# Own places for every piece of a stage in each engine's order, in a two-block transformer with attention, recurrence and experts

**Profiler page.** How to read it: one execution, slowest core, us unless ns; L and a number is a source line. 1 busy time by engine, 2 the same in 40 slices (tenths; PEclk the granted TensorE clock), 3 DMA queues, 4 the chain that set the end, 5 groups by cost and what they waited for, 6 DMA issues and landing times.

```text
span 5530.0 us, 81297 instructions
## 1 busy us (share of the span) xinstructions
PE 4300.2 (78%) x25352; PEld 2458.1 (44%) x25352; DVE 2989.3 (54%) x5283; ACT 2322.0 (42%) x5098; POOL 1843.1 (33%) x2098
## 2 busy tenths in 40 slices
PE   4878777877777887778777787777859999999950
PEld 2444434443444443444444344434435666666630
DVE  4466666666666666766556666666552222222224
ACT  3654444444545444444445454444412333333320
POOL 1344444444444444444434344444430000000026
PEclk9888888888988888988889888888979999999975
DMA  9100000000000000000000000000004222222249
GB/s 292 30 28 20 22 23 21 20 24 25 20 21 28 21 22 23 20 21 28 21 21 20 24 24 21 24 21 20 20 24 133 67 72 84 84 80 77 84 136 346
DMA packets 269887, 291.95 MB, mean 53 GB/s; under 512 B 22416, under 2 KB 259024, under 8 KB 269392
## 3 DMA queue, kind: packets, MB, share of 16 engines
q1 hardware_dynamic: 257104, 252.01, 14.6%
q0 software_dynamic: 12288, 33.83, 1.7%
HBM read 142.27 MB, written 143.52 MB: 52 GB/s over the span
## 4 chain that ended last, share of the span: by engine, by line
PE 42%; DVE 25%; issue 11%; ACT 8%; POOL 5%; DMA 2%; ACTq 0%; POOLq 0%; DVEq 0%; SPq 0%
PE work L847 13%; PE work L1081 10%; PE score L1070 8%; ACT probs_all L1166 4%; PE work L922 3%; PE score L895 3%; PE work L1070 2%; DVE tmp L1663 2%; POOL probs_all L750 2%; DVE ropetmps L1413 2%; DVE rot L1419 1%; PE work L876 1%; DVE stats L1393 1%; DVE rot L1417 1%; POOL probs_all L757 1%
## 5 line engine op out<-in xcount | busy, mean ns | idle before, releaser
L1166 ACT ACTIVATE probs_all<-score 128x384 f32<-128x384 f32 (+2 forms) x2560 | 1120.8, 504 | 1682.0 <-PE score L895 1680.3
L750 POOL TENSOR_SCALAR_AFFINE_SELECT probs_all<-probs_all 128x512 f32<-128x512 f32 x1024 | 700.8, 685 | 2177.2 <-ACT probs_all L1166 2176.1
L922 PE MATMUL work<-probs_all,v_sb 128*32 128x192 f32 (+4 forms) x8192 | 683.8, 403 | 90.4 <-POOL probs_all L757 56.4
L895 PE MATMUL score<-qT,kT 64*128 64x384 f16 (+2 forms) x2560 | 576.0, 362 | 228.5 <-ACT probs_all L1166 221.5
L1004 PE MATMUL work<-zT,bT 128*128 128x512 f32 x512 | 300.3, 729 | 287.4 <-DVE xT L1512 287.4
L895 PEld LDWEIGHTS score<-qT,kT 64*128 64x128 f16 x2560 | 155.6, 94 | 744.0 <-ACT probs_all L1166 397.6
L807 POOL DMA_INDIRECT x_in<-gated,idx x32 | 33.8, 1057 | 1215.9 <-DMA gated<-attn 1203.5
L757 POOL TENSOR_SCALAR_AFFINE_SELECT probs_all<-probs_all 128x512 f32<-128x512 f32 (+1 forms) x512 | 370.3, 723 | 66.2
L922 PEld LDWEIGHTS work<-probs_all,v_sb 128*32 128x32 f32 x8192 | 168.3, 111 | 321.8 <-issue 203.6
L1707 DVE TENSOR_SCALAR probs_all<-score 128x512 f32<-128x512 f32 x80 | 55.4, 692 | 469.0 <-PE score L1070 469.0
L1460 DVE RECIPROCAL rden<-work 128x16 f32<-128x16 f32 x256 | 64.0, 250 | 450.8 <-PE work L930 450.8
(11 more groups left out here) (244 smaller groups left out, 8061.2 us busy)
## 6 DMA issues: line engine op xcount, KB each, us to landing
slots<-zeros SPq DMA_DIRECT2D x72, 520.0 KB, 9.2
gated<-x SPq DMA_DIRECT2D x36, 512.0 KB, 3.0
x_in<-in_x SPq DMA_DIRECT2D x32, 512.0 KB, 4.1
x<-in_x SPq DMA_DIRECT2D x32, 512.0 KB, 3.8
kept_x<-x SPq DMA_DIRECT2D x32, 512.0 KB, 2.9
kept_s<-s_out SPq DMA_DIRECT2D x32, 512.0 KB, 3.1
xn<-slots SPq DMA_DIRECT2D x20, 520.0 KB, 3.8
qk<-slots SPq DMA_DIRECT2D x20, 520.0 KB, 3.9
```

The costliest lines, as they stand in the source:

```text
L750: tri = pool.affine_select(out=pr[:, :, 0:P], in_=pr[:, :, 0:P], compare_op=ALU.is_ge, fill=0.0, base=0, pattern=[[0, GH], [1, P]], channe ...
L895: mm(score[c % 3][:, 0:heads * w].rearrange("p (h w) -> p h w", h=heads), kT[kind][rows_, kb, g // 2, :], qT[kind][rows_, at:at + heads, k ...
L922: last = mm(bank(name)[32 * j:32 * j + 32, kb * P:kb * P + w], v_sb[2 if kind else b][:, kb, 2 * (g // 2) + j % 2, :], pr[:, j, :], start= ...
L1166: f(pr[:, h0:h0 + 2 * heads - 1:2, :], score[chunk % 3][:, 0:heads * w].rearrange("p (h w) -> p h w", h=heads), ACT.Exp, scale=HD ** -0.5) ...
```

**Timings so far.**

- time, median of 3 runs: 5539.37 us (5538.62 to 5540.93)
- profiled execution: time, span: 5531.82 us, 5530.0 us
- PE (TensorE matmul) busy: 4300.2 us, 78%
- DVE (VectorE) busy: 2989.3 us, 54%
- ACT (ScalarE) busy: 2322.0 us, 42%
- POOL (GpSimd) busy: 1843.1 us, 33%
- granted TensorE clock, mean of the span: 0.885
- chain that ended last: PE 42%, DVE 25%, issue 11%, ACT 8%, POOL 5%

**Reference program.**

```python
xn = layernorm(x)
s = xn + global_latent_attn(rmsnorm(xn, norm1_w), ...)   # 16 heads, 4 key heads, causal, rope + qk norm
s = s + local_gqa_attn(rmsnorm(s, norm2_w), ...)         # the same, causal within a window of 64
g = silu(quantize4(xn @ hadamard) @ ternary(weight).T)
x = x + s * g
xn = layernorm(x)
s = linear_recurrence(xn)      # h = lambda * h + B xn (complex); real(C h) + D_skip * xn
g = silu(top1_experts(xn))     # 8 experts, capacity 2560 tokens
out = x + s * g
```

**Patch.** Every piece gets a tick of its own for each engine, in the new table `WHEN`; the ticks of TensorE in `PLAN` change too, and with their order the banks, which are dealt out in that order. SyncE's list of transfers becomes a set of stages in the same pipeline, with ticks. Among VectorE's pieces, the statistics of the first layernorm go from 11 to 2, and its normalization from 14 to 9; the Hadamard product is taken at 34, ahead of the rotary sums (36, where they were at 33); the recurrence's inputs are read at 26 and 38, and its output is added at 54 and 56 (51 and 53 before). No computation is changed.

```diff
 PLAN = [
-    (ENDING, {"a1_0": 9, "a1_1": 9, "o1_0": 11, "o1_1": 14}),
-    (GLOBAL, {"a0_0": 41, "a0_1": 41, "o0_0": 43, "o0_1": 45}),
-    (BETWEEN, {"yT0": 0, "yT1": 0, "p1_0": 3, "p1_1": 4, "p1_2": 6, "p1_3": 7, "k1": 22,
-               "q1_0": 24, "q1_1": 25, "q1_2": 27, "q1_3": 28}),
-    (GATE, {"ffn0": 10, "ffn1": 12}),
-    (BACK, {"zT0": 21, "zT1": 21, "logit": 23, "count": 27}),
-    (RECUR, {"u0_0": 27, "u0_1": 27, "u1_0": 37, "u1_1": 37, "out0": 50, "out1": 52}),
-    (FRONT, {"xT0": 16, "xT1": 16, "p0_0": 20, "p0_1": 22, "p0_2": 24, "p0_3": 29, "had0": 31, "had1": 33,
-             "k0": 42, "q0_0": 44, "q0_1": 46, "q0_2": 48, "q0_3": 49, "qT": 39}),
+    (ENDING, {"a1_0": 10, "a1_1": 6, "o1_0": 11, "o1_1": 14}),
+    (GLOBAL, {"a0_0": 42, "a0_1": 40, "o0_0": 43, "o0_1": 45}),
+    (BETWEEN, {"yT0": 0, "yT1": 4, "p1_0": 2, "p1_1": 5, "p1_2": 8, "p1_3": 10, "k1": 23, "q1_0": 24, "q1_1": 26, "q1_2": 26, "q1_3": 28}),
+    (GATE, {"ffn0": 10, "ffn1": 13}),
+    (BACK, {"zT0": 22, "zT1": 21, "logit": 23, "count": 24}),
+    (RECUR, {"u0_0": 25, "u0_1": 25, "u1_0": 37, "u1_1": 36, "out0": 51, "out1": 57}),
+    (FRONT, {"xT0": 11, "xT1": 12, "p0_0": 20, "p0_1": 22, "p0_2": 25, "p0_3": 30, "had0": 30, "had1": 30, "k0": 46, "q0_0": 49, "q0_1": 49, "q0_2": 49, "q0_3": 52, "qT": 39}),
 ]
 TICK = {n: t for _, names in PLAN for n, t in names.items()}
-TAKEN = {"had0": 36, "had1": 36}
+WHEN = {
+    "stats": 2, "normed": 9, "rstd": 5, "r1": 11, "xT0": 13, "xT1": 11, "p0_0": 20, "p0_1": 23, "p0_2": 26, "p0_3": 28,
+    "p1_0": 4, "p1_1": 5, "p1_2": 8, "p1_3": 11, "square0": 32, "square1": 11, "rope_half0": 31, "rope_half1": 13, "sums0": 36, "sums1": 13,
+    "turned0": 36, "turned1": 15, "rn0": 34, "rn1": 16, "scaled0": 37, "scaled1": 17, "hi0": 38, "hi1": 19, "low0": 42, "low1": 21,
+    "had0": 34, "had1": 34, "round": 36, "qT": 40, "k0": 47, "q0_0": 49, "q0_1": 49, "q0_2": 49, "q0_3": 55, "k1": 24,
+    "q1_0": 25, "q1_1": 27, "q1_2": 27, "q1_3": 27, "ffn0": 10, "ffn1": 13, "gate_exp": 15, "gate_cap": 20, "gate_ln": 23, "gate": 24,
+    "squares": 1, "yT0": 1, "yT1": 6, "a0_0": 42, "o0_0": 44, "o0_1": 46, "a1_0": 8, "o1_0": 12, "o1_1": 15, "x1": 16,
+    "rstd2": 16, "xn2": 19, "zT0": 23, "zT1": 22, "skip": 24, "logit": 24, "logit_exp": 24, "count": 25, "scatter": 25, "u0_0": 26,
+    "u0_sum": 29, "u0_scan": 34, "u0_turn": 34, "u0_hid": 35, "u1_0": 38, "u1_sum": 42, "u1_scan": 45, "u1_turn": 45, "u1_hid": 45, "out0": 54,
+    "out1": 56, "load_x": 1, "store_x1": 13, "load_x1": 15, "store_idx": 29, "store_s": 54, "r0": 18, "r1_": 24, "r2": 32, "r3": 7,
+    "O3": 4, "t3": 6,
+}
...
             def front(s, b):
-                yield 13
+                yield WHEN["rstd"]
                 af.start(s)
                 act.wait_ge(var_ready.sem, var_ready.at(s))
...
-            def prepare_qk(s, kind, chain, tick):
-
-                yield tick
+            def prepare_qk(s, kind, chain):
+
+                yield WHEN[f"sums{kind}"]
                 v.wait_ge(sq_ready[kind].sem, sq_ready[kind].at(s))
...
-                    yield TAKEN[name]
+                    yield WHEN[name]
                     if n == 0:
                         vq.start(s)
...
             def front(s, b):
 
-                yield 11
+                yield WHEN["stats"]
                 vf.start(s)
                 v.wait_ge(x_loaded.sem, x_loaded.at(s))
                 layernorm_stats(vf, x_in, stats[0], mv[0], var_ready)
-                yield 14
+                yield WHEN["normed"]
                 v.wait_ge(rstd_ready.sem, rstd_ready.at(s))
...
             def recur(s, b):
                 for h in range(KT):
-                    at = TICK[f"u{h}_0"] + 1
-                    yield at
+                    yield WHEN[f"u{h}_0"]
...
-                yield from merged(prepare_qk(s, 0, vf, 33), quantize(s))
+                yield from merged(prepare_qk(s, 0, vf), quantize(s))
...
-                    yield TICK[f"out{n}"] + 1
+                    yield WHEN[f"out{n}"]
                     v.wait_ge(skip_ready.sem, skip_ready.at(s))
```

More of the change, by code:

```diff
@@ L580, in zero_slots, with front @@
                                  zeros[:, :].unsqueeze(1).broadcast_to([P, T, ROW])).then_inc(zeroed, 16)
[L582 to L595, removed]
+            def front(s, b):
+                yield WHEN["load_x"]
+                if came(s):
+                    sp.wait_ge(xn_ready.sem, xn_ready.at(s - 1))
+                alone(sp)
+                sp.dma_start(x_in[:, :, :], rows(a["x"], s)).then_inc(x_loaded.sem, 16)
+                if isinstance(s, int) and s < 2:
+                    if s == 0:
+                        sp.wait_ge(setup_p, 1)
+                    zero_slots(s)
@@ new lines, in gating, with back @@
+            def gating(s, b):
+                if not came(s):
+                    yield 0
+                    sp.dma_start(x1[:, :, :], rows(a["x"], s)).then_inc(again_loaded.sem, 16)
+            def back(s, b):
+                yield WHEN["store_x1"]
+                sp.wait_ge(x1_ready.sem, x1_ready.at(s))
+                alone(sp)
+                sp.dma_start(rows(kept_x, s), x1[:, :, :]).then_inc(x1_stored.sem, 16)
+                yield WHEN["load_x1"]
+                if not (isinstance(s, int) and s == NSEQ - 1):
+                    sp.wait_ge(xn2_ready.sem, xn2_ready.at(s))
@@ L596, in turn @@
                     alone(sp)
[L597 to L600, removed]
+                    sp.wait_ge(x1_stored.sem, x1_stored.at(s))
                     alone(sp)
[L602 to L607, removed]
-                    alone(sp)
-                    sp.dma_start(x1[:, :, :], rows(a["x"], t)).then_inc(again_loaded.sem, 16)
@@ L610, in turn @@
[L610 to L628, removed]
+                    sp.dma_start(x1[:, :, :], rows(a["x"], s + 1)).then_inc(again_loaded.sem, 16)
+                yield WHEN["store_idx"]
+                sp.wait_ge(route_ready.sem, route_ready.at(s))
+                alone(sp)
+                sp.dma_start(kept_idx[bass.ds(s * P, P), :], idx[0][:, :]).then_inc(routes_stored.sem, 16)
@@ L631, in _, with recur, nothing @@
+            def recur(s, b):
+                yield WHEN["store_s"]
+                for n in range(2):
+                    sp.wait_ge(taken(f"out{n}"), taken_at(f"out{n}", s))
+                    alone(sp)
+                sp.dma_start(rows(kept_s, s), s_out[:, :, :]).then_inc(s_stored.sem, 16)
+            def nothing(s, b):
+                return iter(())
+            pipeline(sp, front, gating, nothing, nothing, nothing, nothing, back, recur)
             sp.wait_ge(scattered.sem, scattered.at(NSEQ - 1))
@@ L723, in front @@
             def front(s, b):
-                yield 31
+                yield WHEN["rope_half0"]
                 pf.start(s)
@@ L728, in between @@
             def between(s, b):
-                yield 10
+                yield WHEN["rope_half1"]
                 pm.start(s)
@@ L762, in back @@
             def back(s, b):
-                yield 23
+                yield WHEN["skip"]
                 pb.start(s)
@@ L770, in back @@
                                    dskip[:, :].unsqueeze(1).broadcast_to([P, T, D]), ALU.mult).then_inc(skip_ready.sem, 1)
-                yield 30
+                yield WHEN["scatter"]
                 pool.wait_ge(route_ready.sem, route_ready.at(s))
@@ L777, in back @@
                 for t in range(T):
-                    yield 31 + t
+                    yield WHEN["scatter"] + 1 + t
                     pool.indirect_dma_start(
@@ L783, in recur @@
             def recur(s, b):
-                yield TICK["u0_0"] + 8
+                yield WHEN["u0_hid"]
                 pr.start(s)
@@ L787, in recur @@
                     if h:
-                        yield TICK["u1_0"] + 8
+                        yield WHEN["u1_hid"]
                     pool.wait_ge(lru_ready.sem, lru_ready.at(s, h + 1))
@@ L937, in finish @@
                     weighted(s, b, kind, *STEP_ORDER[STEPS_A - LAG + n])
-                yield tick + 6
+                yield tick + WHEN["t3"]
                 to_tokens(s, kind, KVH - 1)
@@ L1132, in prepare_qk @@
                       scale=r[:, t:t + 1]).then_inc(taken(name), 1)
-                yield TICK[name] + (3 if kind else 2)
+                yield WHEN[f"square{kind}"]
                 act.wait_ge(taken(name), taken_at(name, s))
@@ L1137, in prepare_qk @@
                 f(rot[:, :, :], qk[:, :, :], ACT.Square).then_inc(sq_ready[kind].sem, 1)
-                yield TICK[name] + (7 if kind else 6)
+                yield WHEN[f"rn{kind}"]
                 act.wait_ge(ss_ready[kind].sem, ss_ready[kind].at(s))
                 rsqrt(chain, nrm[:, 1, :], nrm[:, 0, :], eps[:, 1:2], 1.0 / HD, nrm[:, 1, :]).then_inc(rn_ready[kind].sem, 1)
-                yield TICK[name] + (11 if kind else 10)
+                yield WHEN[f"hi{kind}"]
                 act.wait_ge(qn_ready[kind].sem, qn_ready[kind].at(s))
```

(62 more changed lines are left out.)

3 lines of the change are left out of this document (1 added, 2 removed).

**Effect.** Run time went down by 2.6%.

The changed kernel takes 5394.84 us (median of 4 runs, 5391.44 to 5396.0) against 5538.99 us before in the same comparison: ratio 0.9739, 95% interval 0.9722 to 0.9756, 144 us or 2.6% faster. Its profiled execution has a span of 5392.1 us.

What follows compares the result with a forecast made beforehand. TensorE was taken as nearest its limit, stalling in the same places each turn. Gains of 7 and 2 us less 2 us back net 7 us a turn, times 32 about 225 us: 5539 to 5315 us, range 5190 to 5450.

Steps and rivals of the forecast that it cites:

- The largest term: TensorE's 9.9 us a turn wait for Hadamard banks: Hadamard pieces ahead of rotary sums and earlier recurrence save 7 us.
- Two microseconds back at the key transposes: Rotary chain to the keys is no shorter, so TensorE waits longer at key transposes: 2 us a turn lost.
- Two microseconds from the early statistics: Norm statistics from place 11 to 2 cut ScalarE's wait; TensorE's 6.6 us a turn exponential wait falls 2 us.
- The net, 7 us a turn or 225 us: Whole pipeline: gains less the key loss, 7 us a turn times 32, taking 5539 to 5315 us.
- The way to end slower: VectorE's order truly limits: whole 9.9 us reappears at key transposes, late output blocks VectorE; about 5640 us; slower 0.11.
- the output part would cost 3 us a turn on VectorE: In the slower case, the output part, now last, blocks VectorE ahead of the local rows, some 3 us a turn.

**Why the prediction was right in direction and too large.**

**The main cause.** The change makes the kernel 144 us faster because TensorE idles less: over 16 turns of the pipeline 385.1 us instead of 452.8, at the same matmuls and nearly the same busy time (1553.7 against 1561.4 us). Two waits in the middle of a turn carry it: the one ahead of the second half of the recurrence's inputs (its second inputs, below), for the banks that the Hadamard pieces free (9.9 to 4.9 us a turn), and the one of the key transposes for the last piece of the keys (3.2 us to none). With the Hadamard pieces put back behind the rotary ones the kernel took 5561 us, with the key transposes put back 5520, with both 5695; with the recurrence's second scans put back ahead of the attention copies 5456, with the output part put back 5450. Each of these moves is needed for the gain, and their costs (166, 126, 67 and 55 us) add up to far more than 144 us, because the order as a whole also loses: without the first two it is 155 us slower than the kernel before.

**The largest term, 7 of the 9.9 us that TensorE waited ahead of the recurrence's second inputs: right place, mis-sized.** Of the 7 us, the forecast gave 5 to the rotary pieces, which no longer stand ahead of the Hadamard pieces, and 2 to the recurrence's first inputs, which come earlier. Measured were 5.0 us in all. One turn of the kernel before, TensorE and then VectorE:

```profile
1556.77 3.68 PE L1004 MATMUL work<-zT,bT 128*128 128x512 f32 x8
...
1584.17 3.78 PE L1004 MATMUL work<-zT,bT 128*128 128x512 f32 x4 [9.91 <-DVE xT L1512]
```

```profile
1561.20 0.69 DVE L1650 TENSOR_TENSOR tmp<-work,cosT 128x512 f32<-128x512 f32 x1
...
1583.24 0.88 DVE L1512 TENSOR_SCALAR xT<-work,sc 128x256 f32<-128x256 f32 x2
```

And one turn of the changed kernel:

```profile
1506.56 3.68 PE L1009 MATMUL work<-zT,bT 128*128 128x512 f32 x8
...
1532.03 6.17 PE L1009 MATMUL work<-zT,bT 128*128 128x512 f32 x8 [4.94 <-DVE xT L1517]
```

```profile
1512.26 0.69 DVE L1654 TENSOR_TENSOR tmp<-work,cosT 128x512 f32<-128x512 f32 x1
...
1531.09 0.88 DVE L1517 TENSOR_SCALAR xT<-work,sc 128x256 f32<-128x256 f32 x2
```

VectorE's chain from its first read of the first inputs to the piece that frees the bank went from 22.9 to 19.7 us only. The rotary pieces left it, but query copies came in, and a bank later in the round is needed, which the second Hadamard piece frees. VectorE also starts this chain 1.3 us later after the inputs, so that the share of the rotary pieces came to 1.9 us and not 5. The other 3.0 us are on TensorE's side, where the forecast had 2: from the start of its first inputs to the wait it now takes 20.5 us instead of 17.5. Half of that is work (18.1 us busy instead of 16.6: a projection and query transposes moved behind the first inputs, and half of the second inputs moved behind the wait); the other half is not a gain, but shorter waits on the way (2.4 us instead of 0.9).

**Two microseconds back at the key transposes: this step failed.** It said that TensorE would wait longer there, since the keys come no sooner. The wait went away, 3.2 us a turn to none, and putting the transposes back cost 126 us. Their four places later were named and then priced at nothing: in them stand the output projections and two attention steps, which TensorE can do while VectorE finishes the keys.

**Two microseconds from the early statistics: this step failed in the sum.** It said that TensorE's wait for exponentials would fall, as ScalarE gets the statistics of the first layernorm sooner. That wait rose, from 6.6 to 8.1 us a turn. The early layernorm by itself does what was forecast: with its pieces alone put back to their old places the wait is 323.6 us over the run instead of 260.8, which is 2.0 us a turn. But only 23 of these 63 us reach the time, and other moves lengthen the same wait by some 3.5 us a turn. Which ones stays open. ScalarE's longer wait for the rotary sums (10.4 to 50.5 us in eight waits) looks like the reason, but two runs speak against it: with the Hadamard pieces put back it is 28.7 us over the run instead of 199.1, and yet TensorE waits longer for exponentials, 278.5 us instead of 260.8; with the Hadamard move alone on the kernel before it is 282.7 us instead of 45.3, and yet TensorE waits less for them, 212.4 us instead of 221.5.

**The net, 7 us a turn or 225 us: measured 4.7 us and 144 us.** The keys came out 5.2 us a turn better than forecast; the exponentials came out 3.5 us and the recurrence's second inputs 2 us worse. That these misses nearly cancel is luck. What is left was given back in waits that the forecast did not have, for VectorE's last rows of the global attention (1.3 to 2.9 us a turn) and for its sums of the output projection (2.3 us), less smaller ones that went away.

**The way to end slower** that the forecast named was that the time won comes back a moment later on TensorE, at the keys, and that the late output part blocks VectorE. The first happens, in another place, if the moves are made on the old order. With the Hadamard pieces put ahead of the rotary ones and nothing else, the kernel took 5541 us: TensorE idled 85 us less and was busy 83 us more, for the same matmuls in the same order. With the key transposes and the second scans moved as well, it took 5530 us. There the long wait is cut into several of 1.7 to 3.5 us, and the granted clock in the stretch behind it falls from 0.85 to 0.65 of 2.4 GHz in the mean of 16 turns, between the levels of 2.4 and 1.2 GHz. That the output part would cost 3 us a turn on VectorE was wrong in sign: moved last it is worth 55 us, and with it put back TensorE's busy time was 38 us longer.

In the last two fortieths of the changed kernel's span TensorE is busy four and zero tenths and is granted 7 and 5 tenths of its clock; in the eight slices ahead of them, the experts, both rows stand at 9. The Trainium skill, TensorE: Matmul & The Clock Gate, section Part 1, says of the clock that the throttled state is the default and that activity releases it. The trace agrees there. Inside the pipeline this does not tell the kernels apart: over 16 turns the one with the three moves is busy 1605 of 2007 us at 0.85, the kernel before 1561 of 2014 us at 0.88.

What stays open: which of the remaining moves lets the three work. The kernel before with these three (Hadamard pieces, key transposes, second scans) and nothing else has 80 of the 131 us of idle time taken out (1229.8 us before, 1149.7 us with them, 1098.5 us in the changed kernel), and loses 74 us of that to longer busy time. The late output part, which the changed kernel needs too, was not tried with them on the old order. That the changed kernel is granted 0.85 in that stretch because it has one wait of 4.9 us before it and one of 2.9 us in it, instead of four short ones, is read from the traces and was not tested by itself.

**What to carry to other kernels.**

In a woven order, price a move by both ends: what the waiting engine can do in the places it gains counts as much as what the other engine does sooner. A move that shows nothing alone can be needed in company, so undo pieces of the final order as well as adding them to the old one. And sum busy time beside idle time: time won at a wait can come back as slower matmuls.

**What the hardware showed.**

A small VectorE instruction took nine times as long beside one of GpSimd. One 128x32 multiplication of the routing takes 184 ns on average before and 1673 ns after, since its new place falls under GpSimd's skip product. From the changed kernel's order in time, VectorE first, then GpSimd:

```profile
1508.20 0.16 DVE L1629 TENSOR_TENSOR base<-base,work 128x8 f32<-128x8 f32 x1
1508.28 1.78 DVE L1630 TENSOR_TENSOR lg<-lg 128x32 f32<-128x32 f32 x1
1510.10 0.19 DVE L1631 TENSOR_REDUCE sc<-lg 128x4 f32<-128x32 f32 x1
```

```profile
1507.66 2.35 POOL L774 TENSOR_TENSOR s_out<-xn,dskip 128x1024 f32<-128x1024 f32 x1
```

The multiplication, with both operands in SBUF, ends 0.05 us after GpSimd's instruction; the one ahead of it, with an operand in PSUM, runs beside GpSimd at its usual 0.16 us. Of the 1.78 us 1.6 are delay, more than the 1.3 us by which VectorE starts the recurrence later after its inputs. It also goes the other way: the second of the recurrence's two scans took 2727 ns on average before and 1257 ns after, as that of the first half no longer stands beside GpSimd's rotary products (4.52 us before and 1.21 us after in the turns read above; two products behind it took the delay instead, 2.06 us each). The kernel before, VectorE and then GpSimd:

```profile
1567.57 4.52 DVE L1663 TENSOR_TENSOR_SCAN tmp<-lam,tmp 128x512 f32<-128x512 f32 x1
```

```profile
1567.90 3.10 POOL L715 TENSOR_TENSOR ropetmps<-qk,rope 128x640 f32<-128x640 f32 x2
```

In all VectorE was busy 80 us longer (2989.3 to 3069.2 us) for the same instructions.

The Trainium skill, SBUF — State Buffer, section Who interferes with whom, says that VectorE and GpSimd share one pair of ports as an exclusive lock, and that a VectorE instruction with two inputs in SBUF contends for it with a GpSimd instruction that reads SBUF. The rows of the multiplication agree, and those of the instruction ahead of it, which ran free.
